# Graph layer and attention on eight cores: message weights moved ahead of the sums, x loaded in four pieces

## The chip, the cores and the metric

One Trainium2 chip, all eight of its cores, each with the same program on its own rotation of the nodes. The time of a run is device microseconds of the slowest core. In the text PE is TensorE, DVE VectorE, ACT ScalarE, and SP the queue that issues the loads.

## The reference

```python
h = relu(layernorm(x))                      # x: 4096 nodes x 128
agg = adj @ h                               # adj: 4096 x 4096
msg = relu(agg @ W_msg.T + b_msg)
gi, gh = msg @ W_ih.T + b_ih, h @ W_hh.T + b_hh      # each split in r, z, n
r, z = sigmoid(gi_r + gh_r), sigmoid(gi_z + gh_z)
n = tanh(gi_n + r * gh_n)
x = x + (1 - z) * n + z * h
h = relu(layernorm(x))
cos = beta * (h @ h.T) / (norm(h) @ norm(h).T + 1e-7)
x = x + softmax(cos + (1 - adj) * -1e9, axis=1) @ h
```

## The kernel before

Every core needs the first layer's result of all nodes (as keys and values of the attention), but only its own 512 rows of the output. It therefore streams the whole of adj through a ring of buffers: 64 loads of 1 MB, each of four units of 128 neighbours by 512 nodes, 256 units in all. The nodes fall into nine blocks (seven of 512, two of 256). For a block, `aggregate` (L1018 to L1023) adds up the units into one PSUM bank: block 0 and some later loads as f32 (two passes, two records per unit), the others split into two f16 halves by ACT (`high`) and DVE (`low`), with three products each.

Behind the sums of a block come the gates of the GRU: ACT copies the sums (`sums`, L474), PE multiplies with W_msg (`message`, through the helper at L1028), ACT adds the bias (L487), PE makes the gate products with the turned h (`turn_h`, turned through the helper at L987), and so on to x1, its norm, its keys and values, while PE already adds up the next block. Logits, exponentials and weighted values of 32 key tiles are woven in. All engines run an order that is written out: a slot is a unit of adj on PE, and the tables STEP, PRE_STEP (block 7) and LAST_STEP (block 8) say how many slots after the end of a block each step stands in each engine's program. Engines work through their programs in order, with semaphores between them.

The start is: x is loaded in three groups of tiles (GROUPS), DVE takes their statistics, the variances and, with a root from ACT, the scales (`scales0`, reciprocal at L634 to shift at L642); ACT makes h (L456), scaled up by 2^18; DVE keeps a running maximum of the own adj columns (`own_max`, L677), which also gives the ring's buffers free; then ACT and DVE split h into halves (L462, L665). Until x is there PE turns the identity over and over (EARLY_FILL). Similar filling products stand in the tail (LATE_FILL), where the search for the worst norm (`worst_of_nodes`, FLAG_SLOT) decides whether a second, general path is needed.

## Time and profile before

| | us |
|---|---|
| runs (median of 3) | 335.9 (335.51 to 360.55) |
| the profiled execution's own time | 337.04 |
| its span, slowest core (2) | 335.5 |
| spans of the eight cores | 331.9 to 335.5 |
| PE / DVE / ACT busy on core 2 | 320.6 / 278.7 / 209.3 |
| moved by DMA on core 2 | 76.66 MB, 229 GB/s over the span |

The span runs from the first to the last instruction of a core, and the execution's own time has the launch around it. Busy time is per engine; PE and DVE overlap nearly everywhere, so their shares don't add up to the span. The rows further down name engine, line, operation, and output<-input; a product of f32 shows as two records.

### The profile page before, as it was taken

How to read it: one execution, taken by the hardware profiler on the slowest of the kernel's cores; microseconds unless marked ns; L12 is line 12 of the kernel's file. 1: busy time of each engine (PE TensorE's matmuls, PEld its weight loads, DVE VectorE, ACT ScalarE, POOL GpSimd, SP SyncE). 2: the span in 40 equal slices, each digit the busy share in tenths (PEclk: the TensorE clock that was granted, in tenths of full speed). 3: DMA queues.
4: the chain of work that ended last, by engine and by line, in shares of the span. 5: the costliest groups of instructions: out<-in, count | busy, mean ns of one | idle time of the engine just before them, and what ended most of it. 6: DMA issues, size and time to landing. Idle time of an engine off the chain costs nothing.

```text
span 335.5 us, 6408 instructions; the slowest of 8 cores (331.9 to 335.5 us)
## 1 busy us (share of the span) xinstructions
PE 320.6 (96%) x1759; PEld 183.9 (55%) x1759; DVE 278.7 (83%) x592; ACT 209.3 (62%) x395; POOL 1.2 (0%) x9
## 2 busy tenths in 40 slices
PE   7977999999999999999999999999999999999984
PEld 7733444544445554554455445554455578876863
DVE  2558994977788998899898988898889988888874
ACT  2135816367858775678567856796497767367442
POOL 1000000000000000000000000000000000000000
PEclk9978999999999999999999999999999999999999
DMA  7998697779962899379957997579938992300001
GB/s 190 321 350 300 208 320 246 244 280 292 301 264 65 317 322 301 126 305 287 320 217 259 283 303 284 216 247 306 357 127 292 286 341 92 127 2 2 3 2 35
DMA packets 11125, 76.66 MB, mean 229 GB/s; under 512 B 1488, under 2 KB 1488, under 8 KB 2000
## 3 DMA queue, kind: packets, MB, share of 16 engines
q1 hardware_dynamic: 10800, 76.22, 67.8%
q8 instruction: 16, 0.26, 0.3%
q14 instruction: 21, 0.17, 0.2%
q10 hardware_dynamic: 288, 0.00, 0.0%
HBM read 75.96 MB, written 0.26 MB: 227 GB/s over the span
## 4 chain that ended last, share of the span: by engine, by line
PE 77%; DVE 8%; DMA 6%; issue 5%; ACT 2%; DVEq 1%; SPq 0%; ACTq 0%
PE ps L1018 23%; PE ps L1028 13%; PE ps L1023 9%; PE ps L1021 9%; PE ps L1022 9%; DMA xs<-x_nodes 6%; PE ps L987 4%; PE ps L1101 2%; PE ps L1103 2%; PE ps L1102 2%; PE ps L1116 1%; PE ps L1119 1%; PE ps L1118 1%; DVE stats L618 1%; DVE p L843 1%
## 5 line engine op out<-in xcount | busy, mean ns | idle before, releaser
L658 DVE SCALAR_TENSOR_TENSOR split_lo<-adj_ring,split_hi 128x1024 f16<-128x1024 f32 x76 | 91.0, 1220 | 3.2 <-ACT split_hi L467 3.2
L1018 PE MATMUL ps<-adj_ring,h 128*128 128x512 f32 (+1 forms) x216 | 89.3, 554 | 2.0 <-ACT h L456 2.0
L467 ACT ACTIVATE split_hi<-adj_ring 128x1024 f16<-128x1024 f32 x76 | 75.8, 1044 | 0.0
L1018 PEld LDWEIGHTS ps<-adj_ring,h 128*128 128x128 f32 x216 | 40.7, 193 | 38.6 <-issue 35.5
L1021 PE MATMUL ps<-split_hi,h_hi 128*128 128x512 f16 (+1 forms) x172 | 60.9, 354 | 0.0
L1022 PE MATMUL ps<-split_lo,h_hi 128*128 128x512 f16 (+1 forms) x172 | 60.9, 354 | 0.0
L1023 PE MATMUL ps<-split_hi,h_lo 128*128 128x512 f16 (+1 forms) x172 | 60.9, 354 | 0.0
L552 ACT ACTIVATE p_hi<-p,p_bias 128x512 f16<-128x512 f32 x32 | 22.9, 715 | 21.9 <-DVE p L843 21.8
L1028 PE MATMUL ps<-msgT,wT 128*128 128x512 f32 (+1 forms) x54 | 25.3, 550 | 0.7 <-ACT zT L498 0.5
L1023 PEld LDWEIGHTS ps<-split_hi,h_lo 128*128 128x128 f16 x172 | 16.8, 98 | 16.0
L1022 PEld LDWEIGHTS ps<-split_lo,h_hi 128*128 128x128 f16 x172 | 16.8, 98 | 15.7 <-issue 5.0
L843 DVE SCALAR_TENSOR_TENSOR p<-ps,keys_part_of_logits,mask_ring 128x512 f32<-128x512 f32 x32 | 23.9, 747 | 1.6 <-issue 0.9
L1021 PEld LDWEIGHTS ps<-split_hi,h_hi 128*128 128x128 f16 x172 | 16.8, 98 | 14.1 <-issue 3.6
L1028 PE MATMUL ps<-hT,wT 128*128 128x512 f32 (+1 forms) x54 | 23.6, 545 | 0.0
L1119 PE MATMUL ps<-xs,p_lo 128*128 128x128 f16 x128 | 23.0, 219 | 0.0
L1118 PE MATMUL ps<-xs,p_hi 128*128 128x128 f16 x128 | 23.0, 219 | 0.0
L1116 PE MATMUL ps<-xs,p_hi 128*128 128x128 f16 x128 | 23.0, 219 | 0.0
L553 ACT ACTIVATE p<-p,p_bias 128x512 f32<-128x512 f32 x32 | 22.6, 707 | 0.0
L858 DVE TENSOR_TENSOR p_lo<-p,p_hi 128x512 f16<-128x512 f32 x32 | 22.0, 687 | 0.5 <-ACT p L553 0.5
L502 ACT ACTIVATE nT<-tT,bias 128x512 f32<-128x512 f32 (+1 forms) x9 | 6.1, 675 | 23.7 <-DVE tT L707 23.7
L852 DVE TENSOR_TENSOR p_sum<-p_sum,p 128x512 f32<-128x512 f32 x28 | 19.2, 686 | 0.0
L511 ACT ACTIVATE z<-x_rest,mean_neg 128x128 f32<-128x128 f32 x28 | 9.0, 390 | 15.3 <-DVE mean_neg L760 15.3
(121 smaller groups left out, 441.4 us busy)
## 6 DMA issues: line engine op xcount, KB each, us to landing
adj_ring<-adj_t SPq DMA_DIRECT2D x62, 1024.0 KB, 8.9
mask_ring<-adj_t SPq DMA_DIRECT2D x8, 1024.0 KB, 6.3
xs<-x_nodes SPq DMA_DIRECT2D x1, 1280.0 KB, 18.6
xs<-x_nodes SPq DMA_DIRECT2D x1, 512.0 KB, 10.9
wT<-weights_t SPq DMA_DIRECT2D x1, 448.0 KB, 28.5
xs<-x_nodes SPq DMA_DIRECT2D x1, 256.0 KB, 3.3
out_nodes<-x_rest SPq DMA_DIRECT2D x1, 256.0 KB, 2.5
bias<-biases ACTq DMA_DIRECT2D x1, 3.5 KB, 3.5
```

What stands on the lines that cost most here:

```text
L467: nc.scalar.activation(split_hi[:, split_buffer(n), :], piece(n), ACT.Copy, scale=A_SCALE).then_inc(s_hi, 1)
L552: nc.scalar.activation(p_hi[:, t % PB, :], p32[:, t % PB, :], ACT.Exp, bias=p_bias[:, :], scale=NEG)
L658: nc.vector.scalar_tensor_tensor(out=split_lo[:, split_buffer(n), :], in0=piece(n), scalar=A_SCALE, in1=split_hi[:, split_buffer(n), :], o ...
L843: nc.vector.scalar_tensor_tensor(out=p32[:, t % PB, :], in0=LOG[t % 2], scalar=part[:, t:t + 1], in1=masks(g)[:, t % Q, :], op0=ALU.mult, ...
L1018: last = nc.tensor.matmul(sums, lhsT=h0[:, j, :], rhs=piece(n)[:, part], start=j == 0, stop=j == NT - 1)
L1021: nc.tensor.matmul(sums, lhsT=h0_hi[:, j, :], rhs=hi, start=j == 0, stop=False)
L1022: nc.tensor.matmul(sums, lhsT=h0_hi[:, j, :], rhs=lo, start=False, stop=False)
L1023: last = nc.tensor.matmul(sums, lhsT=h0_lo[:, j, :], rhs=hi, start=False, stop=j == NT - 1)
L1028: return nc.tensor.matmul(dst, lhsT=wT[:, w, :], rhs=rhs, start=start, stop=stop, skip_group_check=True)
L1116: nc.tensor.matmul(sums, lhsT=block_cols(hi, r), rhs=vals_hi[:, t, :], start=t == 0 and r == 0, stop=False, skip_group_check=True)
L1118: nc.tensor.matmul(sums, lhsT=block_cols(hi, r), rhs=vals_lo[:, t, :], start=False, stop=False, skip_group_check=True)
L1119: last = nc.tensor.matmul(sums, lhsT=block_cols(lo, r), rhs=vals_hi[:, t, :], start=False, stop=final, skip_group_check=True)
```

## The change

W_msg is applied to h ahead of the sums: u = h W (with the rows of W_msg first scaled to length one, and the lengths put back as the scale of the message's activation), so that adj @ u gives the message's argument. h is turned once, at the beginning, for all 32 tiles, in eight groups of four (`turn_h`, `take_h`), and kept for the gates in a buffer that later takes the keys; from each group `message_part` and `take_part` make u, which takes the place of h in `aggregate`. The copies `sums` and the products `message` on PE fall away; the hidden part of n is multiplied ahead of the wait for the message. x comes in four groups, the last of 12 tiles behind the second load of adj; the statistics of following tiles stand between the steps of the scales. The ring has six buffers in place of five, W_msg comes by itself over ACT's queue, and the order tables and fillings are changed.

```diff
-RING, SPLIT = 5, 7
+RING, SPLIT = 6, 7
 MRING, PB = 2, 3
 AHEAD = 3
-GROUPS = ((0, 4), (4, 12), (12, 32))
-WHOLE_LOADS = ((0, 3, 4, 6), (0, 1, 3, 5, 6), (3, 5), (3, 5), (3, 5), (3, 5), (3, 5), (3, 5, 6))
+GROUPS = ((0, 4), (4, 12), (12, 20), (20, 32))
+QUADS = NT // R
+TURN_AT = (1, 3, 5, 8, 12, 16, 20)
+PART_AT = (2, 5, 8, 12, 16, 20, 24)
+WHOLE_LOADS = ((), (0, 1, 3, 5, 6), (3, 5), (3, 5), (3, 5), (3, 5), (3, 5), (3, 5, 6))
...
 LAST_STEP = {
-    "sums taken": 4, "h turned": -4, "msg product": 9, "hT": 1, "msgT": 11, "r, z and hn products": 14,
-    "r, z and hn": 15, "in product": 17, "reset part": 14, "kept part": 14, "candidate's argument": 14,
-    "candidate": 20, "gate": 19, "gru turned": 25, "residual": 20, "norms": 29, "values high": 43, "keys turned": 32,
-    "keys high": 37, "keys low": 37, "values low": 43, "norms kept": 39, "h parts": 14, "centred": 27,
-    "candidate's part": 19, "statistics": 20, "aggregated": 20, "means": 20, "inverse": 27, "inverse's end": 38,
-    "lengths": 39, "values": 39,
+    "msgT": 6, "r, z and hn products": 14, "r, z and hn": 15, "in product": 18, "reset part": 13, "kept part": 14,
+    "candidate's argument": 15, "candidate": 20, "gate": 19, "gru turned": 27, "residual": 20, "norms": 31,
+    "values high": 45, "keys turned": 32, "keys high": 40, "keys low": 38, "values low": 45, "norms kept": 41,
+    "h parts": 14, "centred": 27, "candidate's part": 19, "statistics": 20, "aggregated": 20, "means": 20,
+    "inverse": 29, "inverse's end": 40, "lengths": 41, "values": 43,
 }
-EARLY_FILL, FILL_AFTER = (72, 12), (4,)
-LATE_FILL = ((18, 64), (27, 68), (52, 40), (65, 40))
+EARLY_FILL, FILL_AFTER = (14, 7, 6), (0,)
+LATE_FILL = ((22, 56), (28, 68), (37, 10), (50, 24), (69, 60))
...
+    TURN_BANKS = (GA, GC, AGG[1])
+    PART_BANKS = (GB, LOG[0], LOG[1])
...
         load_x(0)
+        load_x(1)
         load(0)
-        load_x(1)
+        load_x(2)
         load(1)
-        load_x(2)
+        load_x(3)
         for place in range(2, MRING + RING):
             load(place)
-        sp.dma_start(wT[:, :, :], w_in).then_inc(s_w, 16)
+        sp.dma_start(wT[:, 1:7, :], w_in[:, 1:7, :]).then_inc(s_w, 16)
...
+        act.dma_start(w_rows[:, :], w_in[:, 0, :]).then_inc(s_wrows, 16)
...
+        def normalise0(q):
+            act.wait_ge(s_ln, max(m for m in range(len(GROUPS)) if GROUPS[m][0] <= R * q) + 1)
+            for t in range(R * q, R * (q + 1)):
                 nc.scalar.activation(h0[:, t, :], xs[:, t, :], ACT.Relu, bias=ln_shift[:, t:t + 1],
                                      scale=ln_scale[:, t:t + 1]).then_inc(s_h0, 1)
 
-        def h0_high(m):
+        def take_h(q):
+            act.wait_ge(s_hps, q + 1)
+            nc.scalar.activation(hT[:, CH * q:CH * (q + 1)], TURN_BANKS[q % 3], ACT.Copy).then_inc(s_hT, 1)
...
-        def sums(g):
-
+        def message(g):
             act.wait_ge(s_agg, END[g] // 2)
             if g:
-                act.wait_ge(s_msgps, g)
-            nc.scalar.activation(aggT[:, 0:width(g)], AGG[g % 2][:, 0:width(g)], ACT.Copy,
-                                 scale=1.0 / (H_SCALE * A_SCALE)).then_inc(s_aggT, 1)
-
-        def take_h(g):
-            act.wait_ge(s_hps, g + 1)
-            if g >= 2:
-                act.wait_ge(s_kept, g - 1)
-            nc.scalar.activation(hT[:, g % 2, 0:width(g)], GA[:, 0:width(g)], ACT.Copy, scale=1.0 / (H_SCALE * A_SCALE)).then_inc(s_hT, 1)
-
-        def message(g):
-            act.wait_ge(s_msgps, g + 1)
-            if g == 0:
-                act.wait_ge(s_const, 1)
-            nc.scalar.activation(msgT[:, 0:width(g)], GB[:, 0:width(g)], ACT.Relu, bias=bias[:, 0:1]).then_inc(s_msg, 1)
+                act.wait_ge(s_nps, g)
+            else:
+                act.wait_ge(s_const, 2)
+            nc.scalar.activation(msgT[:, 0:width(g)], AGG[g % 2][:, 0:width(g)], ACT.Relu, bias=bias[:, 0:1],
+                                 scale=msg_scale[:, :]).then_inc(s_msg, 1)
...
+        squares_of_weights()
+        root0(0)
+        length_of_weights()
+        normalise0(0)
+        take_h(0)
+        root0(1)
+        normalise0(1)
+        normalise0(2)
+        take_h(1)
+        root0(2)
+        take_h(2)
+        normalise0(3)
+        take_h(3)
+        normalise0(4)
+        root0(3)
+        take_h(4)
+        normalise0(5)
+        take_h(5)
+        normalise0(6)
+        take_h(6)
+        normalise0(7)
+        take_h(7)
         for m in range(len(GROUPS)):
-            h0_whole(m)
-        for m in range(len(GROUPS)):
-            h0_high(m)
+            parts_high(m)
...
+            between = [next0 + (next1 - next0) * k // 4 for k in range(5)]
+            statistics0(between[0], between[1])
             dve.wait_ge(s_root0, m + 1)
-            link(nc.vector.reciprocal(y, y))
-            nc.vector.scalar_tensor_tensor(out=t, in0=y, scalar=-0.5, in1=y, op0=ALU.mult, op1=ALU.mult).then_inc(dve_seq, 1)
-            seq[0] += 1
-            nc.vector.tensor_scalar(scale, y, H_SCALE * A_SCALE, None, ALU.mult).then_inc(s_scaled0, 1)
-            dve.wait_ge(dve_seq, seq[0])
-            link(nc.vector.tensor_tensor(t, t, a, ALU.mult))
-            dve.wait_ge(s_scaled0, m + 1)
-            link(nc.vector.scalar_tensor_tensor(out=scale, in0=t, scalar=1.5, in1=scale, op0=ALU.add, op1=ALU.mult))
+            nc.vector.reciprocal(y, y).then_inc(s_newton0, 1)
+            statistics0(between[1], between[2])
+            dve.wait_ge(s_newton0, 4 * m + 1)
+            nc.vector.scalar_tensor_tensor(out=t, in0=y, scalar=-0.5, in1=y, op0=ALU.mult, op1=ALU.mult).then_inc(s_newton0, 1)
+            statistics0(between[2], between[3])
+            dve.wait_ge(s_newton0, 4 * m + 2)
+            nc.vector.tensor_tensor(t, t, a, ALU.mult).then_inc(s_newton0, 1)
+            statistics0(between[3], between[4])
+            dve.wait_ge(s_newton0, 4 * m + 3)
+            nc.vector.scalar_tensor_tensor(out=scale, in0=t, scalar=1.5, in1=y, op0=ALU.add, op1=ALU.mult).then_inc(s_newton0, 1)
...
+        def scale_weights():
+            dve.wait_ge(s_wlen, 1)
+            link(nc.vector.reciprocal(w_inv[:, :], w_len[:, :]))
+            nc.vector.tensor_scalar(w_rows[:, :], w_rows[:, :], w_inv[:, :], None, ALU.mult).then_inc(s_wscaled, 1)
+            nc.vector.tensor_scalar(msg_scale[:, :], w_len[:, :], 1.0 / (H_SCALE * A_SCALE), None, ALU.mult).then_inc(s_const, 1)
+
+        def take_weights():
+            dve.wait_ge(s_wps, 1)
+            nc.vector.tensor_copy(wT[:, 0, :], LOG[1][:, 0:D]).then_inc(s_wm, 1)
+
+        def take_part(q):
+            dve.wait_ge(s_ups, q + 1)
+            nc.vector.tensor_scalar(u0[:, quad(q), :].rearrange("p r d -> p (r d)"), PART_BANKS[q % 3], H_SCALE * A_SCALE,
+                                    None, ALU.mult).then_inc(s_u, 1)
...
+        wait_x(0)
         statistics0(0, 4)
         variances0(0)
-        scales0(0)
+        floor_weights()
+        scales0(0, 4, 4)
+        scale_weights()
+        wait_x(1)
+        statistics0(4, 8)
+        take_weights()
+        statistics0(8, 12)
+        variances0(1)
+        scales0(1, 12, 12)
+        take_part(0)
+        wait_x(2)
+        statistics0(12, 20)
+        variances0(2)
+        wait_x(3)
+        scales0(2, 20, 28)
+        take_part(1)
+        statistics0(28, 32)
+        variances0(3)
+        scales0(3, 32, 32)
+        take_part(2)
+        own_max(1)
+        own_max(2)
+        take_part(3)
+        own_max(3)
         constants()
-        own_max(1)
-        statistics0(4, 12)
-        variances0(1)
-        scales0(1)
-        statistics0(12, 32)
-        variances0(2)
-        scales0(2)
-        for n in range(2, NPC):
+        own_max(4)
+        take_part(4)
+        own_max(5)
+        own_max(6)
+        take_part(5)
+        own_max(7)
+        own_max(8)
+        take_part(6)
+        own_max(9)
+        own_max(10)
+        take_part(7)
+        for n in range(11, NPC):
             own_max(n)
         for m in range(len(GROUPS)):
-            h0_low(m)
+            parts_low(m)
...
-                        pe.wait_ge(s_h0, j + 1)
-                    last = nc.tensor.matmul(sums, lhsT=h0[:, j, :], rhs=piece(n)[:, part], start=j == 0, stop=j == NT - 1)
+                        pe.wait_ge(s_u, j // R + 1)
+                    last = nc.tensor.matmul(sums, lhsT=u0[:, j, :], rhs=piece(n)[:, part], start=j == 0, stop=j == NT - 1)
                 else:
...
+        def turn_weights():
+            pe.wait_ge(s_wscaled, 1)
+            turn(LOG[1][:, 0:D], w_rows[:, :]).then_inc(s_wps, 1)
+
+        def turn_h(q):
+            for r in range(R):
+                pe.wait_ge(s_h0, R * q + r + 1)
+                last = turn(block_cols(TURN_BANKS[q % 3], r), h0[:, R * q + r, :])
             last.then_inc(s_hps, 1)
 
+        def message_part(q):
+            pe.wait_ge(s_hT, q + 1)
+            if q == 0:
+                pe.wait_ge(s_wm, 1)
+            if q >= 3:
+                pe.wait_ge(s_u, q - 2)
+            for r in range(R):
+                last = nc.tensor.matmul(block_cols(PART_BANKS[q % 3], r), lhsT=hT[:, P * (R * q + r):P * (R * q + r + 1)],
+                                        rhs=wT[:, 0, :], start=True, stop=True, skip_group_check=True)
+            last.then_inc(s_ups, 1)
...
-        def message(g):
-            pe.wait_ge(s_aggT, g + 1)
-            if g:
-                pe.wait_ge(s_qn, g)
-            product(GB[:, 0:width(g)], 0, aggT[:, 0:width(g)]).then_inc(s_msgps, 1)
 
         def gates(g):
             w = width(g)
             msg = msgT[:, 0:w]
+            if g:
+                pe.wait_ge(s_qn, g)
+            product(GB[:, 0:w], 6, hT[:, cols(g)])
...
+        turn_weights()
+        turn_h(0)
+        keep_busy_early(EARLY_FILL[1])
+        message_part(0)
         for s in range(LAST + 1):
+            for q in range(1, QUADS):
+                if s == TURN_AT[q - 1]:
+                    turn_h(q)
+                if s == PART_AT[q - 1]:
+                    message_part(q)
             if s in FILL_AFTER:
-                keep_busy_early(EARLY_FILL[1 + FILL_AFTER.index(s)])
+                keep_busy_early(EARLY_FILL[2 + FILL_AFTER.index(s)])
             for offset, n in LATE_FILL:
                 if s == UNITS + offset:
                     keep_busy_late(n)
             if s < UNITS:
                 aggregate(s)
```

The changes of STEP and PRE_STEP are of the same kind as those of LAST_STEP (by -2 to +4 slots per step) and are left out.

## Rows read from the trace of the kernel before

**Rows 1.** Page: the chain that ended last, shares of the span by engine.
```profile
PE 77%; DVE 8%; DMA 6%; issue 5%; ACT 2%; DVEq 1%; SPq 0%; ACTq 0%
```
**Rows 2.** Busy time by stretch, core 2: PE, PEld, DVE, ACT (POOL), PEclk, DMA share, GB/s.
```profile
0.00:12.00 12.00, 10.03 (x71) 10.06 (x72) 3.21 (x21) 3.34 (x7) 1.24 (x9) 1.00 0.78 215
12.00:19.00 7.00, 5.07 (x23) 2.87 (x21) 4.90 (x26) 0.80 (x3) 0.00 (x0) 1.00 1.01 351
...
131.00:166.00 35.00, 34.83 (x174) 17.73 (x172) 31.87 (x58) 25.65 (x45) 0.00 (x0) 1.00 0.77 260
...
300.60:335.50 34.90, 27.56 (x364) 22.70 (x362) 25.43 (x75) 16.45 (x39) 0.00 (x0) 0.98 0.03 10
```
**Rows 3.** Spans of the cores and their mean granted clock.
```profile
core 0: 333.4 us, clock 0.993
...
core 6: 335.4 us, clock 0.989
```
**Rows 4.** Order on PE: first product of h with the gate weights, core 0, then 6.
```profile
47.50 1.88 PE L1028 MATMUL ps<-hT,wT 128*128 128x512 f32 x4
...
49.27 1.02 PE L1028 MATMUL ps<-hT,wT 128*128 128x512 f32 x2
```
**Rows 5.** The chain in order of time, core 2: start us, us, what.
```profile
2.91 18.64 DMA xs<-x_nodes
21.64 3.98 DVE stats L618 x20
...
27.84 0.29 DVE ln_y L634
29.42 0.50 ACT h L456
...
42.29 0.44 PE ps L987 x4
42.72 6.87 PE ps L1018 x16
```
**Rows 6.** Groups of instructions by line, core 2: busy us, mean ns, idle before.
```profile
L677 DVE TENSOR_TENSOR p<-p,adj_ring 128x1024 f32<-128x1024 f32 x12 | 14.7, 1225 | 1.2
...
L1028 PE MATMUL ps<-aggT,wT 128*128 128x512 f32 (+1 forms) x18 | 8.4, 548 | 0.0
...
L481 ACT ACTIVATE hT<-ps 128x512 f32<-128x512 f32 (+1 forms) x9 | 4.8, 531 | 1.9 <-PE ps L987 1.9
...
L665 DVE SCALAR_TENSOR_TENSOR h_lo<-h,h_hi 128x512 f16<-128x512 f32 (+2 forms) x3 | 4.6, 1575 | 0.0
...
L692 DVE TENSOR_SCALAR one_less_own_max<-ps 128x512 f32<-128x512 f32 x1 | 0.7, 685 | 0.0
```
**Rows 7.** Waits of DVE from 131 to 237 us: us in total, times, longest.
```profile
DVE tT L700 <- ACT qn L497: 2.9, 3, 1.0
```
**Rows 8.** Order on DVE in the tail: the last two mask additions.
```profile
325.43 0.75 DVE L843 SCALAR_TENSOR_TENSOR p<-ps,keys_part_of_logits,mask_ring 128x512 f32<-128x512 f32 x1 [0.17 <-issue]
...
326.91 0.75 DVE L843 SCALAR_TENSOR_TENSOR p<-ps,keys_part_of_logits,mask_ring 128x512 f32<-128x512 f32 x1 [0.40 <-PE ps L1103]
```
**Rows 9.** Order at the start, core 2: h of the first four tiles.
```profile
7.93 1.65 ACT L456 ACTIVATE h<-xs,ln_shift,ln_scale 128x128 f32<-128x128 f32 x4 [1.52 <-DVE ln_shift L642]
```
**Rows 10.** Line L1108, weight loads of f32: ns min/median/max, first and last start.
```profile
L1108 PEld LDWEIGHTS ps<-ones,p_sum x8: 186/192/192, 320.4 to 321.2; 128*128 128x128 f32 x8
```
**Rows 11.** DMA issues, us to landing: core 2 (last x), 1, 6, then beta.
```profile
xs<-x_nodes SPq DMA_DIRECT2D x1, 1280.0 KB, 18.6
...
xs<-x_nodes SPq DMA_DIRECT2D x1, 1280.0 KB, 16.4
...
xs<-x_nodes SPq DMA_DIRECT2D x1, 1280.0 KB, 19.6
...
bt<-beta ACTq DMA_DIRECT2D x1, 0.5 KB, 9.0
```
**Rows 12.** Order on PE, core 6: units 4 to 7, behind a wait.
```profile
21.72 6.68 PE L1018 MATMUL ps<-mask_ring,h 128*128 128x512 f32 x8 [4.36 <-ACT h L456]
```

More of the change, by code:

```diff
@@ L49 @@
 PRE_STEP = {
[L50 to L54 removed]
+    "msgT": 8, "r, z and hn products": 6, "r, z and hn": 12, "in product": 8, "reset part": 9, "kept part": 9,
@@ L55 @@
+    "candidate's argument": 9, "candidate": 12, "gate": 10, "gru turned": 11, "residual": 12, "norms": 19,
+    "values high": 39, "keys turned": 20, "keys high": 19, "keys low": 21, "values low": 40, "norms kept": 35,
+    "h parts": 4, "centred": 19, "candidate's part": 10, "statistics": 12, "aggregated": 13, "means": 13,
+    "inverse": 18, "inverse's end": 26, "lengths": 29, "values": 33,
 }
 LAST_STEP = {
[L57 removed]
```

164 lines of the change are left out of this document (86 added, 78 removed).

## The prediction

> **What bounds the kernel now.** I read the chain of work that ended last, then the busy time by stretch, then the spans of all cores, and last the order of the first 50 us. In the chain the reader is to see that TensorE (PE) holds 77% of the span [rows 1]. The stretches split this in three. Between 131 and 166 us, which is one of the blocks in the middle, PE is busy 34.83 of 35.00 us, with VectorE (DVE) close behind at 31.87 and the transfers at 0.77 of their engines [rows 2]: PE sets the pace and DVE has little to spare. In the last 34.9 us, behind the last sums, PE is busy 27.56 us, part of it with filling products, and the chain there runs over DVE [rows 2]. In the first stretch PE fills and waits. How much the start counts is seen by comparing cores: from the first product of h with the gate weights, just behind the sums of block 0, to its end core 0 needs 333.4 - 47.50 = 285.9 us and core 6 335.4 - 49.27 = 286.1; the other six lie between 285.9 and 286.2 [rows 3, 4]. So the span is the end of block 0 plus a fixed 286 us, and the cores differ by when x came to them and PE got going. I work the sum for core 6, where x comes last.
>
> **What the change takes off the fixed 286 us.** A block's sums no longer pass through a copy and a product with W_msg, and h is no longer turned per block. The 18 product instructions [rows 6] are 9 pairs; a pair of 512 columns takes as long as a unit of adj, 0.86 us (8 units in 6.87 us) [rows 5], so seven pairs and two half ones are 6.9 us. Of these all but the last half pair (0.43) lie on PE before the last sums: 6.45. Of the 32 turns 28 lie behind block 0; four take 0.44 us [rows 5], so 3.05. Together 9.5 us of a bound PE. ScalarE (ACT) loses nine copies of sums and nine of h there; it has slack, so I price that at nothing.
>
> DVE loses nothing in the blocks. Over three blocks it waits 2.9 us for the gate's qn, about 1.0 each [rows 7]. PE saves about 1.3 in a full block (0.86 and 0.44). Once DVE's 1.0 is used up it paces the blocks, 0.3 short in each of six or seven: a loss between 0 and 2, of which I take 0.8, since the new order may shorten its other waits.
>
> In the tail the last two logits come sooner. Before, the search for the worst norm stands ahead of the last two mask additions on DVE, and its turn on PE ahead of the last logits: the additions start at 325.43 and 326.91 [rows 8], 1.48 apart, though one takes 0.75. With "norms kept" at 41 against last logits at 39 the search now stands behind the first of them, and its turn behind the last logits. I take 1.0 off; bounds 0 and 2.0. The other tail steps wait on DVE, whose work stays. The tail's fillings (56, 68, 10, 24 for 64, 68, 40) sit in waits of PE, so nothing.
>
> Fixed part after: 286.1 - 9.5 + 0.8 - 1.0 = 276.4 us.
>
> **What the change adds at the start.** Block 0 now needs u = h W, by fours of tiles: four h on ACT (1.65 [rows 9]), four turns on PE (0.44), a copy (0.6 for 512 columns, with the signals 0.75), four 128-column products, and one DVE operation of 0.69 from PSUM [rows 5, 6]. A 128-column product has two weight loads and a quarter of the columns of a unit's two passes. If loads hide, four products take a unit's time, 0.86, and with a little for the loads 0.9; if load and product follow each other, 1.8. The nearest row is eight f32 loads with one column each, from 320.4 to 321.2: 0.11 apart, as long as the columns of one pass take [rows 10]. I take 0.9 and keep 1.8 for a rival.
>
> First four tiles: their h are out at 9.6 us as now [rows 9]; turns, copy, products and taking, with statistics and scales of tiles 4 to 11 ahead of the taking on DVE, give unit 0 at about 14. Load 0 has x of tiles 4 to 11 ahead of it, 0.5 MB or 2.4 us at 215 GB/s [rows 2]. The rows of W_msg come over ACT's queue, and ACT waits for them ahead of its first root; they are in with the first x at best, and at worst 9.0 us after issue like beta [rows 11], which moves the first four tiles by up to 6 us. Both shift only units 0 to 3, which else end near 20 us and, as the next step shows, have 6 us to spare: nothing, and up to 1 if both come. Without that cover they would cost their length. The other weights, behind one load more on SP's queue, are wanted at 61 us: nothing. The sixth buffer of the ring lets one more load start early; PE waits for no load in the blocks, so nothing.
>
> **The wait that decides.** On DVE the taking of part 1, which units 4 to 7 need, stands behind a wait for the last x and behind the scales of tiles 12 to 19, with the statistics of tiles 20 to 27 between them. In the queue the last x has x of tiles 0 to 19 and loads 0 and 1 ahead of it: to its end the same 4.2 MB as before (4.26 with the rows of W). Before, that transfer took 18.6 us from its issue at 2.9 on core 2, 16.4 on core 1 and 19.6 on core 6 [rows 5, 11], so on core 6 it lands at 22.6. Then 8 statistics at 0.2 (20 in 3.98) are 1.6, and the scales 0.9 to 1.6 (reciprocal to first h 1.58 with nothing between) [rows 5]: 2.9 together, 25.5; the taking 0.7, 26.3. Unit 4 starts at 26.4 on PE, which has waited since about 20. Queued behind it on PE are part 2 and turn 3, and so ACT's next h.
>
> After a wait of 4.36 us core 6 now runs four units in 6.68 us, half speed [rows 12]; I assume the same for about 6 us. From 26.4: unit 4 1.65, part 2 1.75, turn 3 0.85: 30.6. Copy 0.75, four h 1.65, root 0.2, scales 1.6, taking of part 2 0.7, signals 0.1: unit 8 at 35.6. PE's own work to there (units 5 to 7, part 3, turn 4) ends at 35.3, so both agree. Before, unit 8 began at about 28.3 on this core [rows 12]. From here PE runs without a wait: 24 units at 0.859 are 20.6, parts 4 to 7 3.6, turns 5 to 7 1.3, so block 0 ends at 61.1, against 49.3: 11.8 us later. DVE follows: taking of part 7 at 54.9, five running maxima 6.2, the low halves 4.6, a maximum 0.7, the first split of adj 1.2 [rows 6], 67.6; PE wants it 8 units and 5.2 us of gate products after block 0, at 73: covered.
>
> **Sum.** 61.1 + 276.4 is a span of 337.5, against 335.5. The profiled execution's own time is 337.04, 1.5 above its span, and 1.1 above the median 335.9. So 337.5 + 1.5 - 1.1 = **337.9 us**, half a per cent above now. A measurement of this kernel tells about 2%, 6.7 us, from no change: below 329.2 or above 342.6.
>
> **Rivals.**
> *The last x comes early.* If the 16 engines kept step, the bytes moved (215 GB/s to 12 us, then 351 [rows 2]) would reach 4.26 MB at 16.8 us. DVE would have the scales at about 19.8, unit 4 would start at 20.6 with PE's clock up, unit 8 7.1 us later at 27.7 (the same chain at full speed), 7.9 before the forecast: 330.0; with nothing lost to DVE's pace and 2.0 gained in the tail, 328.2. For it: smaller pieces of x. Against it: the same bytes took 16.4 to 19.6 us from issue on every core. The Trainium skill ("DMA: Bandwidth & Descriptors", Specifications, and Anatomy of one DMA) gives 358 GB/s per core and about 2 us of fixed cost, by which, as an estimate, the last x would be in at 15 us; the row says 22.6, and by the page the time would be this rival's 330.0.
> *Slower: DVE takes over.* In the blocks each step of the gates goes PE, ACT, DVE and back. If DVE's 1.0 us of waiting for qn stays, since qn keeps its slot, a block saves 0.3 instead of 1.3: 6 us lost, less the 0.8 counted, gives 343.1. It decides from the point where DVE, 31.87 busy of 35.0 plus gaps in its chains of small steps, has no wait left that shrinks. Against it: the wait is on PE's own gate products, which come sooner.
> *Slower: weight loads not hidden.* 0.9 more for each of parts 3 to 7: 342.4.
> *The clock holds.* Without half speed after the wait unit 8 comes at about 33.4: 335.7; it is inside the forecast's own range.
>
> **How the numbers follow.** Forecast 0.60, its own range 333.5 to 341 (x up to 3 us earlier as on core 1, the clock, DVE's pace 0 to 2, the tail 0 to 2). Early x 0.20, of which 0.12 below 329.2. DVE 0.10, of which 0.08 above 342.6. Weight loads 0.10, half of it above. With 0.02 of the forecast on either side: faster 0.14, slower 0.15, same 0.71. The range 330.0 to 343.0 takes in these cases.
>
> **What would show it.** In the profile after: DVE idle until the last x at 19 to 23 us; PE idle from about 20 to 25 and then at half clock; unit 8 after 33 us; the first product of h at 58 to 61; from there to the end about 276 us; blocks of about 34.3 us; the last two mask additions 0.75 apart. The prediction is wrong if the last x lands before 18 us, if four 128-column products take well over 1 us at full clock, or if blocks stay at 35 us.

## The result

The changed kernel takes 338.5 us (median) where the kernel before takes 336.3 us on the same chip: a ratio of 1.0056, 95% interval 1.0039 to 1.0072. It is slower by half a per cent, within the 2% that count as no change here. The forecast was 337.9 us with a range of 330 to 343. The time came out 0.6 us from the forecast, but by terms that were off and made up for each other. In the span the start was overestimated by 5.1 us, and the tail and the blocks were underestimated by 3.4, so the span is 1.7 us shorter than forecast. And the forecast took the profiled execution for 1.1 us slower than the median, as it was before; this time it is 1.2 us faster than the median, which puts 2.3 us back.

The profiled execution takes 337.29 us with a span of 335.8 us on core 2, its slowest. Against the forecast's sum (a start of 61.1 and a fixed part of 276.4, which is 246.6 from the first product of h with the gate weights to the group of such products of the last block, called the last product from here on, and 29.8 behind it):

| part of the span | before, core 2 | forecast | after, core 2 |
|---|---|---|---|
| to the first product of h | 49.43 | 61.1 | 55.97 |
| from there to the last product of h | 255.25 | 246.6 | 246.95 |
| from there to the end (the tail) | 30.82 | 29.8 | 32.88 |
| span | 335.5 | 337.5 | 335.8 |

### The profile page after: what moved, and what is told of

The parts are those of the page before. It is cut to its first block, busy times and chain, and to the rows that moved or that the text cites. A ratio compares the mean times of both kernels' runs of the same rounds, so it can differ in the third digit from the quotient of the medians.

```text
span 335.8 us, 6413 instructions; the slowest of 8 cores (332.9 to 335.8 us)
## 1 busy us (share of the span) xinstructions
PE 315.0 (94%) x1735; PEld 182.0 (54%) x1735; DVE 283.6 (84%) x609; ACT 207.1 (62%) x390; POOL 1.2 (0%) x9
## 4 chain that ended last, share of the span: by engine, by line
PE 78%; DVE 7%; issue 5%; DMA 5%; ACT 3%; SPq 1%; DVEq 1%; ACTq 0%
PE ps L1119 23%; PE ps L1129 10%; PE ps L1122 9%; PE ps L1124 9%; PE ps L1123 9%; DMA xs<-x_nodes 5%; PE ps L1088 3%; PE ps L1258 2%; PE ps L1212 2%; PE ps L1227 2%; PE ps L1214 2%; PE ps L1213 2%; PE ps L1230 2%; PE ps L1229 2%; PE ps L1148 1%
## 5 line engine op out<-in xcount | busy, mean ns | idle before, releaser
L1119 PE MATMUL ps<-adj_ring,h_then_message_parts 128*128 128x512 f32 (+1 forms) x216 | 88.7, 546 | 0.6 <-DVE h_then_message_parts L713 0.6
L1123 PE MATMUL ps<-split_lo,message_parts_hi 128*128 128x512 f16 (+1 forms) x172 | 60.9, 354 | 0.0
L1124 PE MATMUL ps<-split_hi,message_parts_lo 128*128 128x512 f16 (+1 forms) x172 | 60.9, 354 | 0.0
L1122 PE MATMUL ps<-split_hi,message_parts_hi 128*128 128x512 f16 (+1 forms) x172 | 60.9, 354 | 0.0
L1119 PEld LDWEIGHTS ps<-adj_ring,h_then_message_parts 128*128 128x128 f32 x216 | 39.6, 190 | 31.1 <-issue 28.1
L1123 PEld LDWEIGHTS ps<-split_lo,message_parts_hi 128*128 128x128 f16 x172 | 16.8, 98 | 19.1 <-issue 8.3
L1122 PEld LDWEIGHTS ps<-split_hi,message_parts_hi 128*128 128x128 f16 x172 | 16.8, 98 | 16.6 <-issue 6.0
L916 DVE SCALAR_TENSOR_TENSOR p<-ps,keys_part_of_logits,mask_ring 128x512 f32<-128x512 f32 x32 | 23.9, 746 | 2.1 <-PE ps L1214 1.2
L1124 PEld LDWEIGHTS ps<-split_hi,message_parts_lo 128*128 128x128 f16 x172 | 16.8, 98 | 16.0
L1129 PE MATMUL ps<-msgT,wT 128*128 128x512 f32 (+1 forms) x54 | 23.7, 548 | 1.3 <-ACT zT L530 1.3
L1129 PE MATMUL ps<-hT_then_keys,wT 128*128 128x512 f32 (+1 forms) x54 | 23.4, 545 | 0.0
L585 ACT ACTIVATE p<-p,p_bias 128x512 f32<-128x512 f32 x32 | 22.6, 707 | 0.0
## 6 DMA issues: line engine op xcount, KB each, us to landing
adj_ring<-adj_t SPq DMA_DIRECT2D x62, 1024.0 KB, 10.2
```

What stands on the lines that cost most here:

```text
L916: nc.vector.scalar_tensor_tensor(out=p32[:, t % PB, :], in0=LOG[t % 2], scalar=part[:, t:t + 1], in1=masks(g)[:, t % Q, :], op0=ALU.mult, ...
L1119: last = nc.tensor.matmul(sums, lhsT=u0[:, j, :], rhs=piece(n)[:, part], start=j == 0, stop=j == NT - 1)
L1122: nc.tensor.matmul(sums, lhsT=u0_hi[:, j, :], rhs=hi, start=j == 0, stop=False)
L1123: nc.tensor.matmul(sums, lhsT=u0_hi[:, j, :], rhs=lo, start=False, stop=False)
L1124: last = nc.tensor.matmul(sums, lhsT=u0_lo[:, j, :], rhs=hi, start=False, stop=j == NT - 1)
L1129: return nc.tensor.matmul(dst, lhsT=wT[:, w, :], rhs=rhs, start=start, stop=stop, skip_group_check=True)
```

## The profile of the changed kernel

The start, on TensorE (PE), core 2. Columns as in [rows 4, 12]: start, length, what, and in brackets the idle time ahead of it and what ended it. L1119 is a unit of block 0 (two records each), L1148 the four products of a message part, L1088 turns, L1129 the product of h with the gate weights.

```profile
15.29 1.14 PE L1119 MATMUL ps<-mask_ring,h_then_message_parts 128*128 128x512 f32 x2
16.26 0.60 PE L1088 MATMUL ps<-ident,h_then_message_parts 128*128 128x128 f32 x4
16.70 1.02 PE L1119 MATMUL ps<-mask_ring,h_then_message_parts 128*128 128x512 f32 x2
18.03 1.13 PE L1148 MATMUL ps<-wT,hT_then_keys 128*128 128x128 f32 x8 [0.31 <-ACT hT_then_keys L500]
19.00 1.02 PE L1119 MATMUL ps<-mask_ring,h_then_message_parts 128*128 128x512 f32 x2
19.86 0.60 PE L1088 MATMUL ps<-ident,h_then_message_parts 128*128 128x128 f32 x4
20.29 1.02 PE L1119 MATMUL ps<-mask_ring,h_then_message_parts 128*128 128x512 f32 x2
23.45 1.10 PE L1119 MATMUL ps<-mask_ring,h_then_message_parts 128*128 128x512 f32 x2 [2.13 <-DVE h_then_message_parts L713]
24.38 1.05 PE L1148 MATMUL ps<-wT,hT_then_keys 128*128 128x128 f32 x8
25.27 0.60 PE L1088 MATMUL ps<-ident,h_then_message_parts 128*128 128x128 f32 x4
25.71 2.74 PE L1119 MATMUL ps<-mask_ring,h_then_message_parts 128*128 128x512 f32 x6
28.29 1.05 PE L1148 MATMUL ps<-wT,hT_then_keys 128*128 128x128 f32 x8
29.18 0.60 PE L1088 MATMUL ps<-ident,h_then_message_parts 128*128 128x128 f32 x4
30.41 3.67 PE L1119 MATMUL ps<-adj_ring,h_then_message_parts 128*128 128x512 f32 x8 [0.63 <-DVE h_then_message_parts L713]
...
55.97 1.88 PE L1129 MATMUL ps<-hT_then_keys,wT 128*128 128x512 f32 x4
```

And what unit 4 waits for, on VectorE (DVE): statistics behind the wait for the last x, and the taking of part 1.

```profile
20.47 0.49 DVE L666 BATCH_NORM_STATS2 stats<-xs 128x6 f32<-128x128 f32 x2 [2.88 <-DMA xs<-x_nodes]
...
22.61 0.69 DVE L713 TENSOR_SCALAR h_then_message_parts<-ps 128x512 f32<-128x512 f32 x1
```

The reader is to see three things. The step the forecast named is there: DVE waits 2.88 us for the last x, part 1 is taken at 22.61, and PE idles until 23.45. But the wait on PE is 2.13 us and not 6, since x landed at 20.47 and not at 22.6 (between 18.97 and 20.47 over the eight cores). And no half clock (a granted clock of 0.50, 1.2 of 2.4 GHz) follows on this core: a part's four products (eight records) hold PE for 0.89 (24.38 to 25.27), a turn of four tiles 0.44, units run at 0.86. From unit 8 at 30.41 PE waits for nothing: 25.56 us to the end of block 0, where the forecast had 25.5.

Core 7 of the same execution shows that the half clock of the forecast can come. There PE idles 2.46 us, the granted clock is 0.50 from 24 to 27 us, and the part takes 1.63 and the turn 0.85:

```profile
22.92 1.10 PE L1119 MATMUL ps<-mask_ring,h_then_message_parts 128*128 128x512 f32 x2 [2.46 <-DVE h_then_message_parts L713]
23.85 1.83 PE L1148 MATMUL ps<-wT,hT_then_keys 128*128 128x128 f32 x8
25.48 1.06 PE L1088 MATMUL ps<-ident,h_then_message_parts 128*128 128x128 f32 x4
```

From unit 4 to unit 8 it needs 8.15 us where core 2 needs 6.96, and it is the last to reach the first product of h, at 56.62.

A block in the middle, 34 us of it, core 2 (columns as in [rows 2]), and what DVE waits for where it waited for qn before [rows 7]:

```profile
124.00:158.00 34.00, 33.83 (x169) 16.81 (x168) 32.00 (x59) 24.66 (x43) 0.00 (x0) 1.00 0.82 280
158.00:192.00 34.00, 33.83 (x169) 16.80 (x168) 32.00 (x59) 24.65 (x43) 0.00 (x0) 1.00 0.83 274
```
```profile
DVE tT L789 <- ACT nT L534: 1.0, 3, 0.3
```

PE is still busy for all but 0.17 us. The block is 34.15 us instead of 35.36 (product of h to product of h), 1.21 less; DVE's wait of 1.0 per block for qn is gone and 0.3 for nT is left.

The tail, DVE, core 3, where PE's clock stays up (compare [rows 8]): the last two mask additions (L916) and the search for the worst norm (L874, L875).

```profile
322.64 0.75 DVE L916 SCALAR_TENSOR_TENSOR p<-ps,keys_part_of_logits,mask_ring 128x512 f32<-128x512 f32 x1 [0.92 <-PE ps L1214]
...
323.82 0.18 DVE L874 TENSOR_REDUCE worst_norm_inv<-norm_inv 128x1 f32<-128x32 f32 x1
324.12 0.29 DVE L875 TENSOR_SCALAR own_max_repeated<-ident,worst_norm_inv 128x128 f32<-128x128 f32 x1
324.57 0.75 DVE L916 SCALAR_TENSOR_TENSOR p<-ps,keys_part_of_logits,mask_ring 128x512 f32<-128x512 f32 x1 [0.17 <-issue]
```

The additions are 1.93 us apart, before 1.48: the search stands between them, not behind both. On cores 0 and 2 the granted clock falls as well. The same two microseconds on core 2 and core 3 (the column ahead of the last two is PE's granted clock):

```profile
316.00:318.00 2.00, 2.00 (x22) 2.00 (x20) 1.62 (x8) 1.51 (x4) 0.00 (x0) 0.50 0.03 8
```
```profile
316.00:318.00 2.00, 2.00 (x39) 2.00 (x37) 1.82 (x6) 1.37 (x7) 0.00 (x0) 1.00 0.00 0
```

Core 2 is at 0.50 (1.2 of 2.4 GHz) and gets 22 matmuls done where core 3 does 39. Its tail is 32.88 us; on the six cores without it tails are 31.14 to 31.47, on core 0, also with it, 33.04.

## The experiments

The first theory, after the traces, is **work moved**: the change takes little work from PE. It moves it. Eight parts at 0.89 and eight turns at 0.44 are added ahead of the end of block 0, less one turn that was there before: 10.2 us; 8.3 leave the blocks. Since PE paces both the blocks and, from unit 4 on, the start, the change can win only what it puts into idle time. On core 2 the start is 6.5 us longer, so 10.2 - 6.5 = 3.7 us went into idle time; this is a subtraction and not a row. Of the 6.5 us 3.1 lie ahead of unit 0, which starts at 15.29 instead of 12.16 because its u has to be made first. The rivals: the wait for the last x alone sets the start (PE has slack there); DVE has become the pace of the blocks; the tail is bound elsewhere.

All runs in one table, from each profile: the range over the eight cores of the first product of h, the time from there to the last product of h (blocks), and the tail; then the ratio to the kernel before with its 95% interval. The runs are from several chips, each beside runs of the kernel before on the same chip, so runs are compared by their ratios and not by their times.

| run | first product | blocks | tail | ratio |
|---|---|---|---|---|
| before | 45.8 to 49.4 | 255.2 | 30.6 to 31.0 | 1 |
| changed | 54.5 to 56.6 | 247.0 | 31.1 to 33.0 | 1.0056 [1.0039, 1.0072] |
| e1 parts twice | 59.4 to 60.3 | 247.1 | 31.3 to 34.2 | 1.0230 [1.0186, 1.0274] |
| e2 product back | 54.5 to 57.1 | 253.4 | 31.2 to 31.5 | 1.0276 [1.0244, 1.0308] |
| e3 part 1 first | 52.9 to 54.9 | 247.0 | 31.2 to 31.4 | 0.9980 [0.9959, 1.0002] |
| e12 last x first | 53.2 to 54.9 | 247.0 | 31.2 to 33.0 | 0.9975 [0.9951, 0.9998] |
| e4 search behind | 54.2 to 57.4 | 247.0 | 32.5 to 34.3 | 1.0098 [1.0063, 1.0133] |
| e8 search last | 55.3 to 57.9 | 247.0 | 32.8 to 34.8 | 1.0157 [1.0121, 1.0192] |
| e9 search behind fill | 54.3 to 58.2 | 247.0 | 30.5 to 32.4 | 1.0090 [1.0061, 1.0118] |
| e10 idle filled | 54.7 to 59.0 | 247.0 | 31.2 to 31.5 | 1.0082 [1.0057, 1.0106] |
| e5 order alone | 42.9 to 46.3 | 254.8 | 30.2 to 30.4 | 0.9918 [0.9888, 0.9949] |
| e6 before reordered | 43.2 to 46.8 | 254.9 | 30.3 to 30.6 | 0.9908 [0.9882, 0.9934] |
| e7 after best | 51.5 to 54.8 | 247.0 | 32.9 to 34.6 | 1.0007 [0.9986, 1.0027] |
| e11 after all | 52.2 to 53.9 | 247.0 | 30.6 to 31.3 | 0.9923 [0.9899, 0.9946] |

**e1: does PE pace the start?**

```diff
-            for r in range(R):
+            for r in 2 * list(range(R)):
                 last = nc.tensor.matmul(block_cols(PART_BANKS[q % 3], r), ...
```

> Each message part's four products are issued twice into the same bank, so TensorE gets 8 x 0.9 = 7.2 us more ahead of the end of block 0 and nothing else changes. Theory 'work moved' (TensorE's work is only moved; from unit 4 on TensorE paces the start as it paces the blocks): parts 0 and 1 hide in the wait ahead of unit 4 (2.1 us on core 2, 0.6 to 2.5 on others), parts 2 to 7 don't: the first product of h with the gate weights 4.5 to 6 us later (60.5 to 62 on core 2), everything from there on the same; 343 to 345 us. Rival 'the wait for the last x decides' (TensorE has slack there): under 1.5 us later, 338.5 to 340.

Measured: 343.75 us; the first product of h at 59.85 on core 2, 3.9 later, and 3.6 to 5.1 later over the cores. Work moved holds, a little below its range on the trace. From unit 8 to the first product of h core 2 takes 3.5 us more, which is all that the four more parts behind it cost; of the 7.1 us added in all, what is not paid lies ahead of unit 8, where PE had idled. The wait for the last x cannot alone set the start.

**e2: does PE pace the blocks?**

```diff
             product(GB[:, 0:w], 6, hT[:, cols(g)])
+            product(GB[:, 0:w], 6, hT[:, cols(g)])
```

> In every block the product of h with the hn weights is issued twice, so TensorE gets back the 0.86 us of the message product in each full block (0.43 in the half ones) and no other engine gets anything. Theory 'TensorE still paces the blocks': full blocks go from 34.1 back to 35.0, 6 to 7 us on the span, 344.5 to 345.5 us. Rival 'VectorE has become the pace' (blocks are at 34.1 because VectorE is): the product disappears in TensorE's waits, blocks stay below 34.5, 338.5 to 341.

Measured: 344.61 us; every full block 0.86 longer (34.14 to 35.00), and the stretch from the first to the last product of h 6.4 longer. None of it hides. DVE, busy 32.00 of 34.00 us in the changed kernel, does not pace the blocks.

**e3 and e12: what is the wait for the last x worth?** e3 changes DVE's order alone, e12 SP's queue alone.

```diff
# e3
-        wait_x(3)
-        scales0(2, 20, 28)
+        scales0(2, 20, 20)
         take_part(1)
-        statistics0(28, 32)
+        wait_x(3)
+        statistics0(20, 32)
# e12
-        load(1)
         load_x(3)
+        load(1)
```

> On VectorE the scales of tiles 12 to 19 and the taking of part 1 stand ahead of the wait for the last x; all statistics of the last 12 tiles stand behind it. Theory 'the wait costs its idle time and no more': unit 4 follows unit 3 at 21.3 on core 2 (23.45 now), unit 8 at 28 to 28.5 (30.4 now), the end of block 0 and the span 1.5 to 2.3 us earlier; 336.2 to 337. Rival 'another wait stands behind it' (ScalarE's order, or the scales of the last 12 tiles ahead of part 2): unit 4 earlier, unit 8 not; 338 to 338.5.

> The changed kernel with the last 12 tiles of x loaded ahead of the second load of adj instead of behind it, and nothing else: the x part of the change put back. Theory 'the wait costs its idle time and no more': the last x lands 2 to 3 us earlier (16.5 to 18), unit 4 then waits for load 1, which lands where the last x did (19 to 20.5), and starts at 20.5 to 22 instead of 22 to 23.5; 0.5 to 2 us less, 1.000 to 1.005 of before. Rival 'the place of the last x does not matter, since the same bytes stand ahead of unit 4': unchanged, 1.005 to 1.007.

Measured: 335.35 and 335.31 us, both 0.8% below the changed kernel and level with the kernel before, a little more than either expectation gave. In e3 unit 4 follows unit 3 on every core. In e12 the last x is there when DVE comes to it, on every core, and unit 4 follows unit 3 on seven of eight (on core 2 tiles 12 to 19 were late). Core 0 of e12, PE:

```profile
18.57 1.02 PE L1119 MATMUL ps<-mask_ring,h_then_message_parts 128*128 128x512 f32 x2
19.43 0.60 PE L1088 MATMUL ps<-ident,h_then_message_parts 128*128 128x128 f32 x4
19.86 1.88 PE L1119 MATMUL ps<-mask_ring,h_then_message_parts 128*128 128x512 f32 x4
21.58 1.05 PE L1148 MATMUL ps<-wT,hT_then_keys 128*128 128x128 f32 x8
22.47 0.60 PE L1088 MATMUL ps<-ident,h_then_message_parts 128*128 128x128 f32 x4
22.91 2.74 PE L1119 MATMUL ps<-mask_ring,h_then_message_parts 128*128 128x512 f32 x6
```

The four records from 19.86 are units 3 and 4 without a gap; load 1, though behind the last x now, is not late. So the rival of e12 falls: the place of the last x does matter. The 0.8% are about 2.6 us, with an uncertainty of 0.9, so it is not shown that the runs win more than the 2.13 us that core 2 of the profile had idle. But they can, as the runs that keep the wait tell. In e10, whose start is the changed kernel's, core 0 got its last x at 21.85:

```profile
20.03 1.02 PE L1119 MATMUL ps<-mask_ring,h_then_message_parts 128*128 128x512 f32 x2
24.83 1.56 PE L1119 MATMUL ps<-mask_ring,h_then_message_parts 128*128 128x512 f32 x2 [3.77 <-DVE h_then_message_parts L713]
26.18 1.92 PE L1148 MATMUL ps<-wT,hT_then_keys 128*128 128x128 f32 x8
27.89 1.02 PE L1088 MATMUL ps<-ident,h_then_message_parts 128*128 128x128 f32 x4
28.75 2.75 PE L1119 MATMUL ps<-mask_ring,h_then_message_parts 128*128 128x512 f32 x6
31.33 1.05 PE L1148 MATMUL ps<-wT,hT_then_keys 128*128 128x128 f32 x8
32.22 0.60 PE L1088 MATMUL ps<-ident,h_then_message_parts 128*128 128x128 f32 x4
33.45 3.67 PE L1119 MATMUL ps<-adj_ring,h_then_message_parts 128*128 128x512 f32 x8 [0.63 <-DVE h_then_message_parts L713]
...
59.00 1.45 PE L1129 MATMUL ps<-hT_then_keys,wT 128*128 128x512 f32 x3
```

This is the forecast's core: 3.77 us of idle, then half clock (a part in 1.71, a turn in 0.86), unit 8 at 33.45, the first product of h at 59.00. The forecast's mechanism is real, and it does not need a landing as late as this. Over the six profiles with this start and its wait (the changed kernel, e2, e4, e8, e9, e10; e1 keeps PE busy there) 9 of 48 cores fall to half clock behind the wait, in the four without it (e3, e12, e7, e11) none of 32. The length of the idle spell does not settle it: 1.90 us on core 0 of e8 was followed by half clock, 3.41 on core 7 of e10 was not. The time is that of the slowest core.

**e4, e8, e9: where does the search for the worst norm belong?** e4 puts it behind both additions on DVE. e8 puts it, its turn on PE and its flag behind all products. e9 is e4 with the turn on PE four slots later, behind the 24 fillings.

```diff
# e4 and e9 (LAST_STEP)
-    "norms kept": 41,
+    "norms kept": 45,
# e9, PE
-            if s == FLAG_SLOT + 2:
+            if s == FLAG_SLOT + 6:
# e8, DVE (the turn on PE likewise behind the loop)
-            if s == FLAG_SLOT:
-                worst_of_nodes()
-            if s == FLAG_SLOT + 5:
-                choose_path()
...
+        keep_norms(NB - 1)
+        worst_of_nodes()
         dve.wait_ge(s_dps, 1)
         output(s_pv, s_o)
+        choose_path()
```

> The norms of the last block are kept four slots later, and so the search for the worst norm stands behind both of the last mask additions on VectorE. Theory 'the search between them is why the tail did not shrink': the two additions 0.75 to 0.9 us apart (1.94 now), the time from the last product of h to the end 1.0 to 1.3 shorter, 337.2 to 337.5. Rival 'the last logits or TensorE's clock set the tail': additions closer, the end the same within 0.3 us.

> The changed kernel with the search for the worst norm (keeping the last norms, its turn on TensorE, its flag) behind all products of the tail, and nothing else. Theory 'the search cost the tail on two engines, between the additions on VectorE and ahead of fillings and the weighing on TensorE': additions 0.75 apart and the weighing of tile 30 as soon as its low halves are there: the last part of the tail 0.5 to 0.8 shorter than the 31.2 of the changed kernel, 337 to 337.6 us. Rival 'another chain ends last there': 31.2 stays.

> The changed kernel with the search for the worst norm behind both of the last mask additions on VectorE, and its turn on TensorE behind the 24 fillings (it stays ahead of the weighing of tile 30). Theory 'the turn ahead of the fillings was what ate the shorter distance in e4_search_behind': the additions 0.75 apart, the fillings run while VectorE searches, the weighing of tile 30 starts as soon as its low halves are there; from the last product of h to the end 30.4 to 30.7 where the clock is up (31.2 in the changed kernel), 0.5 to 0.8 us less in the time, 1.003 to 1.005 of before. Rival 'the tail ends on another chain': 31.2 or more.

In e4 the additions are 0.73 apart, and the tail is not 1.0 to 1.3 us shorter, as expected, but 1.3 longer. PE, core 3 of e4, shows why:

```profile
326.43 0.30 PE L1088 MATMUL ps<-ident,own_max_repeated 128*128 128x128 f32 x1 [2.30 <-DVE own_max_repeated L875]
326.57 2.56 PE L1258 MATMUL ps<-q_hi 128*128 128x128 f16 x24
328.93 0.29 PE L1219 MATMUL ps<-ones,p_hi 128*128 128x1 f16 x4
```

The turn of the search stands on PE ahead of 24 fillings and of the weighing of tile 30. It now waits 2.30 us, where it waited 1.69 before the edit, the fillings behind it run into half clock (granted 0.50 from 327 on; 2.36 us for 24, on core 3 of the changed kernel 1.48), and the weighing begins at 328.93, though its low halves were ready at 326.9. The wait of 2.30 is there on all eight cores, the half clock behind it on six; the other two, cores 1 and 5, were at half clock earlier in the tail, as cores 0 and 2 of the changed kernel. In e8 the turn no longer stands there, and the outputs are staged 27.5 us behind the last product of h, 28.25 before the edit. But the flag, on which every engine branches at the end, comes last. Core 5 of e8, DVE:

```profile
328.92 1.13 DVE L1035 SCALAR_TENSOR_TENSOR x_rest<-ps,denominators_inverted,x_own 128x128 f32<-128x128 f32 x4 [0.44 <-PE ps L1229]
...
330.35 0.15 DVE L880 TENSOR_SCALAR eps_counts_flag<-worst_norm_inv 128x1 int32<-128x1 f32 x1
```

From the flag at 330.50 to the end of the span at 335.3 are 4.8 us; in the changed kernel the flag came 3.4 us ahead of the staged outputs, and from those to the end were 3.0. e8 turned one wait into another, and its time is longer, not shorter as expected. e9 has neither: tails of 30.45 to 30.98 on seven cores, 0.5 to 0.7 shorter than the changed kernel's, and 32.44 on core 3, where the clock fell. Its time, 1.0090, is not shorter as expected. In its profile core 4 reached the first product of h only at 58.16, behind an x that landed at 21.78 and at half clock.

**e10: the half clock in the tail.**

```diff
-LATE_FILL = ((22, 56), (28, 68), ...
+LATE_FILL = ((22, 70), (27, 14), (28, 68), ...
```

> The changed kernel with 14 more fillings in each of the two idle spells of TensorE (0.8 and 0.9 us) ahead of the turn of the last gates, and nothing else. Theory 'the half clock in the tail, which cost 1.7 us on cores 0 and 2, follows these two idle spells': no core at half clock between 312 and 322 us, all tails 31.1 to 31.5, 0.5 to 1.0 us less in the time, 1.002 to 1.004 of before. Rival 'the clock falls there for another reason': some cores still at half clock with a tail of 32.8 or more, and the time as the changed kernel's, 1.005 to 1.007.

Measured: no core below full clock between 300 and 330 us, tails 31.15 to 31.45, as expected of the trace. The time did not follow (1.0082; two cores reached the first product of h at 57.7 and 59.0, both at half clock behind the wait for the last x). Over all profiles with the changed kernel's fillings there, 13 of 72 cores show half clock in this place (some 8 to 18 us behind the last product of h); with the idle spells filled (e10, e11) 0 of 16, and 0 of 24 in the kernel before, e5 and e6. That fits the idle spells as the cause; it does not prove it.

**e5 and e6: the order of the loads without the moved weights.** Both start from the kernel before.

```diff
# e5; e6 also has load(2) ahead of load_x(3)
-GROUPS = ((0, 4), (4, 12), (12, 32))
+GROUPS = ((0, 4), (4, 12), (12, 20), (20, 32))
...
         load_x(0)
-        load(0)
         load_x(1)
-        load(1)
+        load(0)
         load_x(2)
+        load(1)
+        load_x(3)
...
-        statistics0(12, 32)
-        variances0(2)
-        scales0(2)
+        statistics0(12, 20)
+        variances0(2)
+        scales0(2)
+        statistics0(20, 32)
+        variances0(3)
+        scales0(3)
# e6: statistics and scales of tiles 4 to 19 ahead of constants() and own_max(1),
#     those of the last 12 behind own_max(3); no 12 fillings ahead of unit 4
```

> The kernel before with x in four groups, loaded in the new order (tiles 0 to 11, load 0, tiles 12 to 19, load 1, the last 12 tiles), and with scales of its own for each group; the message weights stay behind the sums. Theory 'work moved': the new order is a gain by itself, which the change spends on the parts. The wait ahead of unit 12 goes (1.95 us on core 2), unit 4 is no longer late on cores 0, 2, 4 and 6, and all cores reach the first product of h at 45.3 to 46.5 as cores 1, 3, 5 and 7 do now (45.8 to 46.3); from there 286 us; span 331.5 to 332.5, 331.5 to 333 us. Rival 'the order matters only for the moved weights': block 0 ends as before, 335 to 336.

> The kernel before with x in four groups, loaded as tiles 0 to 11, load 0, tiles 12 to 19, loads 1 and 2, the last 12 tiles; on VectorE the statistics and scales of tiles 4 to 19 stand ahead of the small constants and the first running maximum, and the 12 filling turns ahead of unit 4 are gone. No weights are moved. Theory 'work moved' (TensorE paces everything behind the first loads, so moving W_msg to the start can at best fill idle time there, and a start without idle time is worth more without the move): units 4 to 7 follow units 0 to 3, unit 8 waits for load 2 at 20 to 21, the first product of h at 41.5 to 43, then 286 us, span 327.5 to 329, 327.5 to 329.5 us. Rival 'x's bytes set the start anyway': unit 8 not before 24, 331.5 to 333. Rival 'VectorE's running maxima come late': block 0 ends early but TensorE waits for the first split of adj in block 1, over 330.

Measured: 333.55 and 333.19 us, faster than both kernels: 0.8 and 0.9% below the kernel before, which is less than the 2% that count as a change here, but clear of the intervals. In e5 the first products of h, at 42.9 to 46.3, and the spans, up to 331.4, came out as expected or earlier, while the time is half a us above its 331.5 to 333. Part of the gain can lie in the clock: in the kernel before seven of eight cores run at half clock for three us or more behind the wait ahead of unit 4 (units 4 to 7 take 5.37 us on core 2 where units 0 to 3 take 3.60), in e5 none does. e6 missed its 41.5 to 43 and its 327.5 to 329.5 us: it did bring unit 8 to 20.1 on core 0, and PE then waits for the loads themselves. Core 0 of e6, PE:

```profile
16.59 3.67 PE L1024 MATMUL ps<-mask_ring,h 128*128 128x512 f32 x8 [0.27 <-DMA mask_ring<-adj_t]
20.10 3.60 PE L1024 MATMUL ps<-adj_ring,h 128*128 128x512 f32 x8
27.38 12.23 PE L1024 MATMUL ps<-adj_ring,h 128*128 128x512 f32 x24 [3.69 <-DMA adj_ring<-adj_t]
```

Unit 12 waits 3.69 us for load 3, which has all of x and loads 0 to 2 ahead of it. With the waits for DVE gone the transfers set the start, at 43 to 47 us. On core 0 half clock comes on top: the 24 records take 12.23 us, on core 3, where the clock stays up, 10.54.

**e7 and e11: the changed kernel with its waits taken out.** e7 is e3 with part 2 taken ahead of the scales of the last 12 tiles, their root ahead of h of tiles 16 to 19, and the search as in e8. e11 has the search as in e9 and the fillings of e10.

```diff
# e7 and e11, beside e3 (DVE, then ACT)
         variances0(3)
-        scales0(3, 32, 32)
         take_part(2)
+        scales0(3, 32, 32)
...
-        normalise0(4)
         root0(3)
+        normalise0(4)
```

> The changed kernel with part 1 taken ahead of the wait for the last x, part 2 ahead of the scales of the last 12 tiles and their root ahead of h of tiles 16 to 19, and with the search for the worst norm (keeping the last norms, its turn, its flag) behind all products of the tail. Theory 'work moved': TensorE's last wait in the start (0.6 us ahead of unit 8) goes, the first product of h at 52.3 to 54.3, blocks 246.95, tail 30.3 to 30.8: span 330 to 331.5, 333.5 to 334.5 us. The start can't go below unit 0 at about 14 and 39 us of TensorE's work.

> The changed kernel with all of it: part 1 ahead of the wait for the last x, part 2 ahead of the scales of the last 12 tiles and their root ahead of h of tiles 16 to 19; the search behind both additions with its turn behind the fillings; 28 fillings in the idle spells of the tail. Theory 'work moved': first product of h at 51.5 to 54.8, blocks 246.95, tail 30.5: slowest span 331 to 332.3, 332 to 334 us, 0.989 to 0.994 of before, level with the kernel before in the new order of loads (0.992 and 0.991): TensorE's work is the same, and what the moved weights win in the blocks they cost at the start.

Measured: e7 336.42 us instead of 333.5 to 334.5, its first products of h about as expected (51.5 to 54.8), its tails spoilt by the flag (32.9 and more). e11 333.42 us, 0.9923, in its range. PE runs from part 1 to the end of block 0 without a wait and still cannot reach the first product of h before 52.2. It is level with e5 and e6, which do not move the weights. Its unit 0 starts at 14.6 to 16.0 us, that of e5 at 11.6 to 13.1; no run makes the first u sooner, so that the change could win with an earlier unit 0 is not ruled out.

## Why the prediction came out, step by step

**The weights loaded, units 0 to 3 hidden**: right in the sum. Unit 0 came at 15.29 on core 2 instead of about 14, in cover.

**The last x at 22.6, unit 4 at 26.4**: mis-sized. The forecast took core 6's landing of before, on the ground that the same bytes stand ahead. In the profile the last x landed at 18.97 to 20.47 (core 6 at 20.01), on core 2 the scales with their statistics took 2.14 instead of 2.9, and unit 4 started at 23.45, 2.9 sooner than forecast. Why the same bytes landed earlier here, and at 21.85 in e10, no run tells. The estimate from the Trainium skill ("DMA: Bandwidth & Descriptors", Specifications and Anatomy of one DMA, where the 2 us of fixed cost stand for transfers that GpSimd issues, while these come over SP's queue) put the last x at 15 us; the trace does not agree, by 4 to 5.5 us. The early-x rival fell with it: 330 us was not reached even with the wait taken out (e3, e12: 335.3).

**Half speed for 6 us after that wait**: did not come on core 2, the slowest, after 2.13 us of idle; it came on core 7 after 2.46 and in e10 on core 0 after 3.77, for about 3 us and not 6. The forecast counted it in full; that the clock holds was among its rivals, inside its own range, and on the slowest core that one came. On core 2, from unit 4 to unit 8 the forecast had 9.2, at full clock 7.0; measured 6.96. These two terms, x and the clock, are the 5.1 us by which the start was overestimated. The rest of the chain, unit 8 to the end of block 0, held to 0.1 us, and with it 0.9 for four products: the rival of weight loads that don't hide fell.

**Blocks, 9.5 less and 0.8 back to DVE**: the sum held (8.7 forecast, 8.3 measured), the split didn't. e2 shows that DVE takes nothing back. PE itself freed less than 9.5: a block in the middle 1.21 to 1.28 of 1.30, the one behind block 0 only 0.5, since it has waits of 0.6 of its own there, for zT and z. The rival "DVE takes over" fell.

**Tail, 1.0 less**: wrong, and the mistake is one of reading the program. The forecast put the search behind the first addition and counted that as out of the way; the second addition is behind the search, and 1.48 apart became 1.93. With the clock up the tail is 0.4 longer instead of 1.0 shorter. On cores 0 and 2 half clock adds 1.7, which the forecast held to be covered by the fillings: they had moved from ahead of logits 29 to where PE idles 0.82 and 0.92 us around them. e9 shows that the 0.5 to 0.7 can be had.

**From the span to the time, 0.4 more**: mis-sized. The forecast added 1.5 for the launch, which held (337.29 and 335.8), and took 1.1 off for a profiled execution slower than the median. Here it was 1.2 faster than the median, 338.5.

So that the time was met to 0.6 us is luck: an overestimated start (5.1) hid an underestimated tail (3.1) and blocks (0.35), and the 1.7 that was left was more than made up by the step to the median (2.3). What bounded the change was named: PE paces the blocks, and the start pays. What was not seen is that this is nearly one account. Most of the work in the start is the work taken from the blocks.

## What to carry to other kernels

Before moving work from a loop to the start, add up the engine that paces both: here 10.2 us went in and 8.3 came out, and only idle time in the start could pay for the rest. Try the order of loads and of the queues by itself first; here it gave 0.8% without the move, and with the move (e11) no more. When a small step is moved out of a chain, look at its other halves on the other engines too: the search had three, and each wrong place cost more than the step.

## What the runs showed of the hardware that was not expected

The same queue of transfers landed its last x (4.2 MB from the start) between 18.7 and 21.85 us on different cores and executions of the same start, and a later landing can cost more than its own length: on core 0 of e10 it came 1.4 us later than on core 2 of the changed kernel, the first product of h 3.0 later, with PE at half clock for 3 us.

Idle spells of about two us and more were sometimes followed by half clock and sometimes not, and not in the order of their lengths. In the start it came behind 1.90 us (e8, core 0), 1.98 (kernel before, core 2), 2.46 (changed, core 7) and 3.77 (e10, core 0), and did not behind 2.13 (changed, core 2), 2.66 (e4, core 4) and 3.41 (e10, core 7). In the tail it came after two spells of 0.82 and 0.92 us on some cores and not on others, under the same instructions.

When the flag that every engine loads and branches on came last (e8, core 5), 4.8 us passed from its writing to the end, and the end was 5.2 us behind the staged outputs; with an early flag (changed, core 3) it was 3.0. Whether the times of e9 and e10 are really above that of the changed kernel stays open: the intervals of the ratios overlap, their profiles have late landings and half clock in the start, and the changed kernel was not run again beside them.
